# A graph network's first layer: summing gathered x by relation before the product with W_r, in place of a table of x W_r

**Trace summary.** How to read it: one execution, slowest core, us unless ns; L and a number is a source line. 1 busy time by engine, 2 the same in 40 slices (tenths; PEclk the granted TensorE clock), 3 DMA queues, 4 the chain that set the end, 5 groups by cost and what they waited for, 6 DMA issues and landing times.

```text
span 4052.1 us, 79889 instructions
## 1 busy us (share of the span) xinstructions
PE 2232.3 (55%) x16127; PEld 1956.3 (48%) x16128; DVE 1896.2 (47%) x8496; ACT 1515.1 (37%) x8437; POOL 2899.3 (72%) x3106
## 2 busy tenths in 40 slices
PE   5833444444444444444445666666666667666666
PEld 1333433333343333343434566666666666566666
DVE  6722222222222222222225666666666666666664
ACT  4800000000000000000003677677667677677675
POOL 3067777777777777777776777777777777777775
PEclk8956656665565566556656778777778777778777
DMA  7821111111111111111112222222222222222221
GB/s 241 330 55 30 31 29 31 29 31 29 31 30 31 30 30 31 30 31 30 31 29 52 62 62 66 60 61 63 61 63 63 61 64 63 60 63 62 61 63 45
DMA packets 211767, 235.76 MB, mean 58 GB/s; under 512 B 124613, under 2 KB 124662, under 8 KB 211286
## 3 DMA queue, kind: packets, MB, share of 16 engines
q0 software_dynamic: 96960, 99.48, 12.9%
q1 hardware_dynamic: 114454, 133.24, 10.8%
HBM read 169.88 MB, written 62.61 MB: 57 GB/s over the span
## 4 chain that ended last, share of the span: by engine, by line
POOL 32%; issue 26%; PE 11%; DVE 10%; ACT 9%; DVEq 6%; ACTq 3%; DMA 1%; SPq 1%; POOLq 0%
POOL gat L556 32%; ACT picked L688 5%; DVE picked L973 5%; PE bank L1057 4%; DVEq L364 3%; PE bank L1037 2%; ACTq L364 2%; DVE onehot L341 2%; DVEq L811 2%; DVE r L988 2%; PE bank L1123 1%; ACT oh_t L680 1%; PE bank L1135 1%; SPq L395 1%; PE bank L1137 1%
## 5 line engine op out<-in xcount | busy, mean ns | idle before, releaser
L556 POOL DMA_INDIRECT gat<-y_tab,idx x1563 | 1475.7, 944 | 601.5 <-issue 473.0
L556 POOL DMA_INDIRECT gat<-p_tab,idx x1467 | 1384.2, 944 | 475.9 <-issue 432.4
L1057 PE MATMUL bank<-onehot,gat 128*65 128x128 f32 x3126 | 703.6, 417 | 1028.5 <-issue 752.6
L1057 PEld LDWEIGHTS bank<-onehot,gat 128*65 128x65 f32 x3126 | 636.4, 227 | 1079.7 <-issue 1079.7
L688 ACT ACTIVATE picked<-acc 64x1 f32 x6912 | 772.5, 195 | 255.6 <-issue 246.9
L973 DVE TENSOR_TENSOR picked<-acc,zero 64x1 f32<-64x1 f32 x5376 | 704.7, 159 | 211.4 <-issue 205.5
L629 ACT ACTIVATE xs<-acc 65x256 f32 (+3 forms) x98 | 40.0, 408 | 1496.8 <-DVE acc L814 1496.8
L1057 PE MATMUL bank<-onehot,r 128*64 128x128 f32 x3126 | 462.6, 311 | 191.6 <-ACT r L695 191.3
L807 DVE COPY idx<-rel_i 128x8 int32 (+1 forms) x200 | 34.8, 175 | 1102.3 <-PE bank L1057 1098.9
L1057 PEld LDWEIGHTS bank<-onehot,r 128*64 128x64 f32 x3126 | 410.3, 159 | 210.7 <-ACT r L695 203.4
L341 DVE TENSOR_TENSOR onehot<-bank,dloc 128x1024 f32<-128x1024 f32 x392 | 477.8, 1219 | 69.9 <-issue 64.2
(11 more groups left out here) (122 smaller groups left out, 1871.2 us busy)
## 6 DMA issues: line engine op xcount, KB each, us to landing
y_tab<-onehot SPq DMA_DIRECT2D x98, 512.0 KB, 2.7
ea<-edge_t SPq DMA_DIRECT2D x196, 256.0 KB
gat<-y_tab,idx POOLq DMA_INDIRECT x1563, 2.4
gat<-p_tab,idx POOLq DMA_INDIRECT x1467
qwin<-q_tab SPq DMA_DIRECT2D x196, 48.0 KB
acc<-x_t SPq DMA_DIRECT2D x2, 2869.0 KB, 26.5
q_tab<-q_st SPq DMA_DIRECT2D x49, 96.0 KB, 1.8
p_tab<-p_st SPq DMA_DIRECT2D x49, 64.0 KB, 1.7
```

The lines of the kernel that those rows point to most:

```text
L556: pool.indirect_dma_start(gat[:, t.slot, j, 0:D], None, table, bass.IndirectOffsetOnAxis(ap=idx[:, t.slot, j:j + 1], axis=0)).then_inc(gat ...
L1057: mm = pe.matmul(ps[0:width, 0:W], rows[:, j, :], hot[:, j * W:(j + 1) * W], start=(j == 0), stop=(j == n - 1))
```

**Old kernel.**

| what | value |
|---|---|
| time, median of 3 | 4060.32 us (4053.36 to 4061.04) |
| the profiled execution | 4054.07 us, span 4052.1 us |
| busy share | GpSimd 72%, TensorE 55%, VectorE 47%, ScalarE 37% |
| granted TensorE clock, mean | 0.698 |
| gathers of the first layer | 1563, busy 1475.7 us |
| gathers of the second layer | 1467, busy 1384.2 us |
| picks by ScalarE, second layer | 6912, busy 772.5 us, idle before them 255.6 us |

**Computes.**

```python
# layer 0: relation by relation
h_src = feat[src]
for r in range(16):
    mask = etypes == r
    msg = msg + h_src * mask[:, None] @ weight[r]
x = layernorm(x + segment_sum(msg, dst))
# layer 1
h = silu(concat([edge_attr, x[src], x[dst]]) @ W1_msg + b1_msg)
m = segment_mean(h @ W2_msg + b2_msg, dst)
hu = silu(concat([x, m]) @ W1_upd + b1_upd)
x = layernorm(x + hu @ W2_upd + b2_upd)
```

**Modification.** The table and its stage are gone. The first layer gathers rows of x itself. Tiles are now 128 consecutive edges, so that each tile touches at most 16 nodes. VectorE writes each gathered row twice, multiplied by 1 or 0 in `sides` (relation below 8, or not); the one-hot has 128 columns, 8 relations x 16 nodes. One product per tile then sums rows by relation and node into a PSUM bank (8 x 64 columns), at a column that a register gives; each half group has its own bank, which a product of zeros clears first. VectorE adds each bank (128 x 512) into `agg`, a ring of 1024 nodes in SBUF. Every four groups TensorE multiplies 256 finished nodes by the weights, eight products of 256 columns, ScalarE clears them in the ring, and the middle follows. Two tiles of every 32 are now picked as columns of x in the first layer too (44 of 64 columns per group by ScalarE, 20 by VectorE). Key tables are made ahead of the loop; the first 32 gathers are issued during that. The second layer sums messages and degrees in a ring as well, and computes the inverse degree there. All loops but one are unrolled by 16 groups.

```diff
-    y_tab = nc.dram_tensor("y_tab", (NP * R, D), F32).ap()
...
+        agg = sb("agg", [P, HR, RING + WH])
...
+            pool.wait_ge(s_src0, 16)
+            for s in range(U):
+                for j in range(T):
+                    gather(gat[:, s, j, 0:D], src_i[:, s * T + j:s * T + j + 1], x_rows, r_gat[s])
...
-                pipeline(pool, NG, 0, gather(r_idx, r_gat, y_tab, tiles))
...
+                            ins.then_inc(r_by_act, 1)
+                    if t := chunk_of(at(MIDDLE + 1)):
+                        act.wait_ge(m_mid, t.n + 1)
+                        nothing = zero[:, :].rearrange("p (a b) -> p a b", a=1)
+                        if t.place == 0:
+                            act.activation(agg[:, :, RING:], nothing.to_broadcast([P, HR, WH]), ACT.Copy)
+                        act.activation(agg[:, :, ring_cols(t)], nothing.to_broadcast([P, HR, 2 * P]), ACT.Copy)\
+                            .then_inc(m_zero, 1)
+                    if t := chunk_of(at(MIDDLE + 2)):
+                        deviation_1(t)
...
+            dve.tensor_scalar(low_i, rel_i, HR - 1, None, ALU.bitwise_and).then_inc(s_rel, 1)
+            dve.wait_ge(s_rel, 17)
+            dve.scalar_tensor_tensor(key[:, :], low_i, float(WT), d_1, ALU.mult, ALU.add).then_inc(s_prep, 1)
...
+            def by_side(t, first, n, rows):
+                to = apart[:, t.slot % 2, first:first + n, :].rearrange("p t (s f) -> p t s f", s=2)
+                side = sides[:, bass.ds(t.n * T + first, n), :]
+                return dve.tensor_tensor(
+                    to, rows.rearrange("p t (a f) -> p t a f", a=1).to_broadcast([P, n, 2, D]),
+                    side.rearrange("p t (s a) -> p t s a", a=1).to_broadcast([P, n, 2, D]), ALU.mult)
...
                 def rel_step(at):
...
-                        window_onehot(dve, onehot[:, t.slot, :], dloc_of(t.n)).then_inc(r_hot, 1)
+                        wait_from(dve, r_seg, t, U, H)
+                        window_onehot(dve, onehot[:, t.slot, :], key[:, bass.ds(t.n * T, T)]).then_inc(r_hot, 1)
...
+                                                    tabs[0:D, bass.ds(node, 1)], zero[0:D, :], ALU.add)
+                        if t.slot == U - 1:
+                            ins.then_inc(r_by_dve, 1)
                     if t := at(1):
...
+                        if by_engine_1(t):
...
+                            by_side(t, n, BY_1, mid_ps[:, 2 * P:2 * P + BY_1 * D]
+                                    .rearrange("p (t f) -> p t f", f=D))
+                        by_side(t, 0, n, gat[:, t.slot, 0:n, 0:D]).then_inc(r_two, 1)
+                        dve.wait_ge(r_two, t.n + 1)
+                        put_idx(t.n + U, t.slot, r_idx)
+                    if t := at(2):
+                        _, at_ = nc.values_load_multi_w_load_instructions(
+                            roff_i[0:1, bass.ds(t.n * H, H)], engines=[dve.engine], min_val=0, max_val=RING - 1,
+                            skip_runtime_bounds_check_because="they are masked to the ring")
+                        if t.slot == 0:
+                            wait_from(dve, m_zero, chunk_of(t), 3)
+                        for h in range(H):
+                            dve.wait_ge(r_seg, t.n * H + (h + 1))
+                            wait_from(dve, r_acc, t, 1, H, h)
+                            win = agg[:, :, bass.ds(at_[h], WH)]
+                            ps = half_ps[t.slot % 2 * H + h][:, :].rearrange("p (k n) -> p k n", n=WH)
+                            dve.tensor_tensor(win, ps, win, ALU.add).then_inc(r_acc, 1)
                     if t := chunk_of(at(MIDDLE + 1)):
...
+                        dve.tensor_tensor(xs[0:D, :], mid_ps[0:D, 0:2 * P], tabs[0:D, chunk_cols(t)], ALU.add)\
+                            .then_inc(m_x, 1)
+                    if t := chunk_of(at(MIDDLE + 3)):
+                        middle(t, True)
+                    if t := chunk_of(at(MIDDLE + 4)):
...
+            def relations(t):
+                cols = agg[:, :, ring_cols(t)]
+                for k in range(HR):
+                    mm = pe.matmul(mid_ps[0:D, 0:2 * P], w_st[:, k, :], cols[:, k, :],
+                                   start=(k == 0), stop=(k == HR - 1 and t.place > 0))
+                if t.place == 0:
+                    for k in range(HR):
+                        mm = pe.matmul(mid_ps[0:D, 0:WH], w_st[:, k, :], agg[:, k, RING:RING + WH],
+                                       start=False, stop=(k == HR - 1))
+                mm.then_inc(m_mid, 1)
...
                 def rel_step(at):
                     if t := chunk_of(at(MIDDLE)):
...
+                        pe.wait_ge(r_acc, min(U * t.n + U + 3, NG) * H if isinstance(t.n, int)
+                                   else t.n * (U * H) + (U + 3) * H)
+                        wait_from(pe, m_x, t, 1)
+                        relations(t)
+                    if t := chunk_of(at(MIDDLE + 1)):
                         middle(t)
...
+                        if not (isinstance(t.n, int) and t.n in (0, NC - 1)):
+                            pe.wait_ge(r_by_act, t.n)
+                            pe.wait_ge(r_by_dve, t.n)
+                            pe.wait_ge(r_two, t.n * U)
+                            for b in range(BY_1):
+                                mm = pe.matmul(mid_ps[:, 2 * P + b * D:2 * P + (b + 1) * D],
+                                               picked[0:D, t.place % 2, (BY_ENGINE - BY_1 + b) * P:][:, 0:P], ident[0:D, 0:D],
+                                               start=True, stop=True)
+                            mm.then_inc(r_tr, 1)
+                    if t := at(1):
+                        _, at_ = nc.values_load_multi_w_load_instructions(
+                            toff_i[0:1, bass.ds(t.n * T, T)], engines=[pe.engine], min_val=0, max_val=WH - WT,
+                            skip_runtime_bounds_check_because="the branch has checked them")
...
+                        for h in range(H):
+                            ps = half_ps[t.slot % 2 * H + h]
+                            wait_from(pe, r_acc, t, 2, H, h + 1 - H)
+                            here = [j for j in range(h * T // H, (h + 1) * T // H) if j < tiles(t)]
+                            mm = pe.matmul(ps[:, :], zero_bf[0:1, 0:P], zero_bf[0:1, 0:512], start=True,
+                                           stop=not here)
+                            to = ps[:, :].rearrange("p (k n) -> p k n", n=WH)
+                            for j in here:
+                                hot = onehot[:, t.slot, j * W:(j + 1) * W]
+                                mm = pe.matmul(to[:, :, bass.ds(at_[j], WT)], apart[:, t.slot % 2, j, :],
+                                               hot.rearrange("p (k n) -> p k n", n=WT), start=False,
+                                               stop=(j == here[-1]))
+                            mm.then_inc(r_seg, 1)
+                pipeline(pe, NG, MIDDLE + 4, rel_step, unroll=LAP)
             with pe.Else():
```

More of the change, by code:

```diff
@@ L20 @@
 U = 4
-BY_ENGINE = 2
-BY_ACT, BY_DVE = 36, 28
-LOADED = 16
+LAP = 16
+H = 2
+WH = 64
+WT = 16
+RING = 1024
 EPS = 1e-5
 EPS_MEAN = 1e-6
-Turn = namedtuple("Turn", "n round slot place")
+BY_1, BY_2 = 2, 2
+BY_ENGINE = max(BY_1, BY_2)
+ACT_1, DVE_1 = 44, 20
+ACT_2, DVE_2 = 36, 28
+LOADED = 16
+Turn = namedtuple("Turn", "n round slot place lap")
 def pipeline(eng, total, depth, step, unroll=U, peeled=1):
@@ new lines, in gnn_kernel, with spare @@
+        base_i = lists[32:33, NG * H:NG * (H + 1)]
+        eoff_i = lists[32:33, NG * (H + 1):NG * (H + 2)]
+        rows_i = lists[D:D1, 0:U * BY_ENGINE * P].rearrange("p (u e) -> p u e", u=U)
+        zero_bf = lists[D:D1, U * BY_ENGINE * P:U * BY_ENGINE * P + 256].bitcast(BF16)
+        x1u_1 = x1u[:, :, :].rearrange("p b f -> p (b f)")
+        at_ = iter(range(0, NB * 2 * D))
+        def spare(n, rows=P):
+            first = next(at_)
+            for _ in range(n - 1):
+                next(at_)
+            return x1u_1[0:rows, first:first + n]
@@ new lines, in gnn_kernel @@
+        tb_i = spare(NT).bitcast(I32)
+        low_i = tb_i
+        tb_f = spare(NT)
+        g_off = tb_f
+        tb_c, d_1, t_off = spare(NT), spare(NT), spare(NT)
+        part, part_hi, low, lim, up = (spare(NG * H) for _ in range(5))
+        part_i = spare(NG * H).bitcast(I32)
+        iota_s = spare(W)
+        center, w_raw, w_u1b, w_m2t, w_u2 = (spare(n, k) for n, k in ((D, D), (4 * D, D), (D, D), (D1, D), (D, D1)))
+        onehot_1 = onehot[:, :, :].rearrange("p u e -> p (u e)")
+        hot_bf = onehot_1.bitcast(BF16)
@@ new lines, in gnn_kernel @@
+        apart_1 = apart[:, :, :, :].rearrange("p s t f -> p (s t f)")
+        dst_i = apart_1[:, 0:NT].bitcast(I32)
+        rel_i = onehot_1[:, 0:NT].bitcast(I32)
+        qwin = apart_1[:, 0:384].bitcast(BF16).rearrange("p (u f) -> p u f", u=U)
+        pre_u = apart_1[:, 384:384 + 2 * D].rearrange("p (b f) -> p b f", b=2)
```

(162 more changed lines are left out.)

865 lines of the change are left out of this document (397 added, 468 removed).

**Outcome.** Change in run time: -4.8%.

The changed kernel takes 3865.6 us (median of 4, 3852.2 to 3873.0) against 4059.7 us before: ratio 0.952, 95% interval 0.949 to 0.955, 194 us less.

What follows compares the result with a forecast made beforehand. The prediction took GpSimd's gather issue to bound the first layer: 68 us start, 1796 us for 1437 gathers, 30 us drain and 1870 us second layer sum to 3764 us; 31 us allowance gives 3795 us, range 3745 to 3930 us.

Steps and rivals of the forecast that it cites:

- GpSimd bounds the first layer, and the count of gathers sets its length: First layer: GpSimd, issuing one gather per tile, sets the pace; 1437 gathers after the early ones take 1796 us.
- The rival: First layer: TensorE and VectorE waits and dynamic PSUM addresses stretch groups to 11.1 us; kernel about 4140 us; slower 0.06.
- The table stage goes and early gathers cover the preparation, with the loop's first gather at about 68 us: Kernel start: about 212 us of table stage go; 32 early gathers run beside an estimated 50 us of key preparation.
- A gather keeps its 1.25 us: First layer, GpSimd: a gather is busy 0.944 us; with issue a tile costs 1.25 us, as before.
- 94 gathers fewer save 117 us: First layer: other engines pick two tiles in 32, leaving GpSimd 1437 gathers after 32 early ones, at 1.25 us each.
- VectorE needs 8.6 us a group, less than GpSimd's 9.35 us: First layer: one-hot, picks, doubling, adds and other work total 8.6 us on VectorE, so GpSimd's gathers set the rate.
- 31 us for groups that miss the gather rate: First layer: allowance of 31 us for VectorE waiting where relation products and segment sums fall into one turn.
- The turn between the layers grows to about 30 us: Between the layers: the drain grows from 17 to about 30 us, as eight f32 products of 256 columns join it.
- The second layer keeps its 1870 us: Second layer: it keeps its gathers and its time of 1870 us.
- the sum without allowance: Whole kernel: start, first-layer loop, drain and second layer add up to 3764 us, before 31 us is added.

**Why the prediction was right, and which terms missed.**

The forecast was 3795 us, 3745 to 3930 us, faster. The kernel takes 3865.6 us, faster by 194 us and inside the range, but 71 us above the forecast. **The main cause of the gain is that GpSimd, which issues one indirect gather per tile and paces both layers, starts at 5.8 us and not at 213.2 us, since no table of x W_r has to be made first; next come 94 gathers that other engines replace.** The table by itself was measured: with 20 of its 98 blocks the kernel before took 3931.1 us and not 4055.7 us.

**GpSimd bounds the first layer, and the count of gathers sets its length: right.** In the changed kernel its 1437 gathers of the loop wait for nothing but issue (438.0 us in all). The rival, in which waits between TensorE and VectorE stretch a group of tiles to 11.1 us, did not come: a group took 9.68 us (7.5 gathers of 1.291 us).

**The table stage goes and early gathers cover the preparation, with the loop's first gather at about 68 us: right, the term 13 us too large.** The first gather of the loop starts at 55.0 us without a pause. The 32 before it took 1.54 us each, as some were held beside VectorE's preparation.

**A gather keeps its 1.25 us: this step failed.** It was taken from the kernel before as if nothing on another engine could change it. In the changed first layer a gather comes every 1.291 us in the loop. Of the 1426 that start between 60 and 1900 us, 112 take 1.02 to 1.97 us in place of 0.944 us, and all overlap the instruction with which VectorE writes the gathered rows twice, times the 1-or-0 factors. It reads both inputs from SBUF. With the second factor taken from PSUM, so that rows were no longer parted by relation, the gathers were back at 944 ns and the kernel took 3817.4 us, 48 us less. Among the changed kernel's own instructions it is the same: a gather that starts inside the one-hot (one input in PSUM) was not held in 130 of 130 cases, and one that starts beside a preparation step with two float32 inputs in SBUF took 2.03 us. The Trainium skill, "SBUF — State Buffer", section "Who interferes with whom", has the rule: a VectorE instruction with two SBUF inputs contends with a GpSimd instruction that reads SBUF. This trace agrees: 117 of 117 gathers that start well inside the doubling are held, and none of 132 once one input is in PSUM. The same section infers that `tensor_tensor` leaves descriptor generation alone. The trace fits that too: none of 114 gathers already under way when a doubling began was lengthened, so what is held lies near a gather's start. That it is the reading of the gather's indices from SBUF is likely and not shown.

**94 gathers fewer save 117 us: right as a count, too much as a gain.** Without the picks the kernel took 3923.8 us, so they are worth 58 us by the medians and 74 us between the profiled executions. With picks VectorE no longer waits for each group's rows, and its doubling holds gathers for longer: 60.4 us in all against 18.0 us.

**VectorE needs 8.6 us a group, less than GpSimd's 9.35 us: about right for VectorE's own work, too small for the group with its waits.** Its terms held one by one (one-hot 1.21, doubling 1.17, an add 0.69, a pick 0.153 us busy). With gathers at 944 ns a group took 9.46 us (1.261 us x 7.5); without VectorE's waits for TensorE's sums (25.7 us in 400 us) and for ScalarE (3.1 us) that is 8.8 us. GpSimd then waited 19.7 us in 400 us for indices. The forecast had 31 us for groups that miss the gather rate. In that run this would be 18 us over the layer (1.261 against 1.249 us); in the changed kernel it was nothing, since its held gathers are slower still.

**The turn between the layers grows to about 30 us: right.** It was 31.9 us.

**The second layer keeps its 1870 us: this failed by 39 us** (1909.4 us, against 1867.5 us before). Only the first layer was looked at, while the change also gives the second a ring, the degrees and other loops, on engines that had hardly any room. Its gathers stayed at 944 ns, but GpSimd's waits for new indices grew from 24 to 79 us. Moving four columns a group from VectorE to ScalarE made the kernel 18 us slower. The longer loops are not likely the cause: in the kernel before they made it 15 us faster (4041.6 us). Waiting ahead of the register load and not behind it gave 10 to 20 us back (3844.7 us). Where the rest comes from, the extra work on the degrees, the ring's clearing or slower register loads, was not tried and stays open.

Put together for the profiled execution: the sum without allowance was 3764 us; the start was 13 us shorter, the loop of the first layer 58 us longer, the turn 2 us and the second layer 39 us longer, which is its 3850 us. The median is 15 us above that. The forecast came closer than these misses because the 31 us put on for another reason, which measured nothing, covered a part of them. That is luck, and it lay inside its range because the misses were small beside a gain of over 320 us by the start and the count, not because each step held.

**What to carry to other kernels.**

Where one engine issues a gather per tile, count what stands ahead of its first gather and how many it issues; here these two gave the whole gain, though TensorE and VectorE do more work than before. Then ask of every new VectorE instruction beside the gathers whether it reads two operands from SBUF: one of 1.2 us a group lengthened the gathers by 60 us in all, and a form with one operand in PSUM by nothing. And when an engine is given more picks, check the phase in which its long instructions now fall.

**What the runs showed of the hardware.**

- An indirect gather on GpSimd (944 ns) that starts well inside a 128x1024 `tensor_tensor` of VectorE with both inputs in SBUF is held, and ends 0.81 to 0.84 us behind the end of that instruction (117 of 117 that start over 0.05 us behind its start and over 0.135 us before its end). One that is under way when the instruction starts is not lengthened (114 of 114), so what is held is near its start. With one input in PSUM none is held (132 of 132 beside the doubling so changed, 130 of 130 beside the one-hot).
- Two inputs are not the only case, and these hold a gather under way too. Three early gathers, beside the preparation, end 0.12 to 0.13 us behind a conversion or `tensor_scalar` of 1568 columns with one tensor input: the one at 7.17 us, which a conversion of 0.98 us met 0.06 us after its start (1.15 us), the one at 14.05 us (3.54 us) and the one at 17.90 us (2.40 us). This was read from the trace and not tried by itself.
- The small picks of VectorE (64x1, both inputs in SBUF, 159 ns) beside the second layer's gathers leave them at 944 ns.
- A loop body of twice the length halved the number of VectorE's pauses of some 3 us (21 to 10 in the second layer) and saved 15 us in the kernel before.
- Between the kernels, a tile of rows of x (3 MB in all), of 8 MB of the table or of all its 51 MB is gathered in the same 944 ns of GpSimd's time, if nothing holds it.
